# The multiplications of the heads with their reciprocals on GpSimd instead of VectorE, and a new order of the slots

## What was changed

The function `normalise_heads` moves from the VectorE block to the GpSimd block, with its waits and its semaphore. In GpSimd's order it stands among its other operations: the low parts of the probabilities (two after the second `S` of slots 1, 3, 4, 5 and 7), the additions of the rotation and `rstd`. The order of the words in all slots and the table of the banks are new. The sets of words of a step stay as they were.

```diff
--- before.py
+++ after.py
@@ -58,19 +58,19 @@
 
 
 SLOTS = [
-    "s4 s5 s6 S0 xT0 un m mul0 mul1 S1 qt2 xT0 qt2 m m qt2 m qt2 m m",
-    "un s7 S0 m ql2 mT1 qkv02 S1 s8 m qkv12 m m m m",
-    "m s9 un s10 S0 s11 recip1 S1 m qt3 qt3 qkv00 m m ql3 mT2 qt3 qt3 m m qkv10",
-    "S0 m s12 m kt0 s13 m un S1 m m m mul2 mul3",
-    "yT0 s14 kt0 kt0 un kt0 m m m yT0 s15 S0 S1 kl0 yT0 m m m mT3",
-    "un S0 qt0 m qt0 yT0 qt0 m stats qt0 m m ql0 S1 zT0 zT0 m recip0 m qkv01",
-    "S0 rstd m s0 s1 S1 m s2 m s3 un qkv11 m m qt1 qt1 m mT0",
-    "qt1 qt1 S0 un m ql1 m m m m norm S1 m",
+    "s4 S0 xT0 s5 s6 xT0 mul0 S1 mul1 m un m m qt2 qt2 qt2 m qt2 m s7 m",
+    "un ql2 S0 m mT1 qkv02 S1 m s8 qkv12 m m m m",
+    "m s9 s10 S0 recip1 m S1 s11 m un qkv00 qt3 ql3 qt3 qt3 m qt3 m mT2 m",
+    "qkv10 m m S0 m S1 s12 s13 m kt0 mul2 m un mul3 kt0 m",
+    "kt0 kt0 yT0 kl0 s14 m m yT0 un m m S0 s15 S1 yT0 m mT3 m",
+    "qt0 un S0 yT0 m stats qt0 qt0 qt0 S1 zT0 m ql0 m m recip0 zT0 qkv01 m m",
+    "s0 rstd S0 m s1 m m m s2 m s3 S1 m un qt1 qkv11 mT0 qt1",
+    "un qt1 qt1 m ql1 S0 m m m m norm S1 m",
 ]
 
 
 
-BANKS = "3012021201230231302312302303120312"
+BANKS = "1023023201230231031322302130130231"
 
 
 def parsed(slots):
@@ -526,11 +526,22 @@
                 pool.tensor_tensor(qk_rot[:, ch, 8 * n:8 * n + heads, :], rot_a[k % 2][:, 0:heads, :],
                                    rot_b[k % 2][:, 0:heads, :], ALU.add).then_inc(rot_ready, 1)
 
+            def normalise_heads(st, quarter, batch):
+
+                half, two = quarter // 2, slice(2 * quarter, 2 * quarter + 2)
+                own = slice(quarter % 2 * 2, quarter % 2 * 2 + 2)
+                if quarter % 2 == 0:
+                    pool.wait_ge(second_in[half], st.count(16, 16, batch))
+                    pool.wait_ge(recip_in[half], st.count(32, 32, batch))
+                pool.tensor_tensor(o_t[:, two, :], o_un[:, half, 0, own, :], o_t[:, two, :], ALU.mult).then_inc(o_t_ready, 1)
+
             def step(st):
                 for s in range(TAIL_SLOTS if st.tail else PAIRS):
                     for place, w in slot_order(st, s):
                         if w[0] == "rstd":
                             rsqrt(st.count(1, 1, 2))
+                        if w[0] == "mul":
+                            normalise_heads(st, w[1], -1)
                         if w == ("scores", 1) and s in SPLIT_PAIRS:
                             for jc in range(C):
                                 pool.wait_ge(probs_ready, st.count(16, 2 * s + jc + 1))
@@ -803,15 +814,6 @@
                 dve.wait_ge(sums_in[half], st.count(16, 16, batch))
                 dve.reciprocal(recip[:, :], sums[:, :]).then_inc(recip_ready, 1)
 
-            def normalise_heads(st, quarter, batch):
-
-                half, two = quarter // 2, slice(2 * quarter, 2 * quarter + 2)
-                own = slice(quarter % 2 * 2, quarter % 2 * 2 + 2)
-                if quarter % 2 == 0:
-                    dve.wait_ge(second_in[half], st.count(16, 16, batch))
-                    dve.wait_ge(recip_in[half], st.count(32, 32, batch))
-                dve.tensor_tensor(o_t[:, two, :], o_un[:, half, 0, own, :], o_t[:, two, :], ALU.mult).then_inc(o_t_ready, 1)
-
             def gate(n):
 
                 if n == 0:
@@ -877,8 +879,6 @@
                             normalise_tokens(st.count(1, 1, 2), 0 if st.number == B - 2 else st.batch(2))
                         elif w[0] == "recip":
                             reciprocals(st, w[1], -w[1])
-                        elif w[0] == "mul":
-                            normalise_heads(st, w[1], -1)
                         elif w[0] == "kl":
                             k_low(st)
                         elif w[0] == "ql":
```

## What the kernel has to compute

```python
def reference(x, Wq, Wkv, Wo, bo, w1, b1, w2, b2, c, wmod):   # x 16x256x128, c 16x128, inputs float32
    mod = (_silu(c) @ wmod).reshape(16, 6, 1, -1)
    sa, ca, ga, sb, cb, gb = (mod[:, 0], mod[:, 1], mod[:, 2], mod[:, 3], mod[:, 4], mod[:, 5])
    ga = (2 * (ga >= 0) - 1) * jnp.maximum(jnp.abs(ga), 0.25)       # gb in the same way
    h = _layernorm(x, axis=-1) * (1 + ca) + sa
    x = x + ga * attn(h)
    h = _layernorm(x, axis=-1) * (1 + cb) + sb
    return x + gb * ffn(h)

def attn(x):    # 16 heads of 64, 4 heads of keys and values
    q = (x @ Wq).reshape(b, n, 16, 64).transpose(0, 2, 1, 3)
    kv = (x @ Wkv).reshape(b, n, 8, 64)
    k, v = kv[:, :, :4].transpose(0, 2, 1, 3), kv[:, :, 4:].transpose(0, 2, 1, 3)
    q = q * cos + _rotate_half(q) * sin;  k = k * cos + _rotate_half(k) * sin
    k, v = jnp.repeat(k, 4, axis=1), jnp.repeat(v, 4, axis=1)
    attn = softmax(jnp.einsum('bhid,bhjd->bhij', q, k) * 64 ** -0.5)
    out = jnp.einsum('bhij,bhjd->bhid', attn, v)
    return out.transpose(0, 2, 1, 3).reshape(b, n, 1024) @ Wo + bo

def ffn(x):     # weights become mean(|w|) of their row times sign(w)
    return gelu(x @ binarize(w1).T + b1, approximate=False) @ binarize(w2).T + b2
```

## Where the time went without the edit

| | whole run | 113 to 533 us (12 steps of the loop) |
|---|---|---|
| span, us | 654.2 | 420.0 |
| PE busy, us | 622.2 | 416.32 |
| PE weight loads, us | 448.0 | 295.19 |
| DVE busy, us | 552.2 | 376.84 |
| ACT busy, us | 502.9 | 337.36 |
| POOL busy, us | 335.8 | 242.98 |
| granted clock of TensorE | 0.997 | 1.00 |

### Profiler output for the unedited kernel

One profiled execution on the slowest core, in us unless ns is written; L12 is line 12 of the kernel. 1 busy time (PEld: TensorE's weight loads), 2 busy tenths in 40 slices (PEclk: granted clock), 3 DMA queues, 4 the chain that ended last, 5 costly groups with the idle time before them and its releaser, 6 DMA issues.

```text
span 654.2 us, 11739 instructions
## 1 busy us (share of the span) xinstructions
PE 622.2 (95%) x3029; PEld 448.0 (68%) x3029; DVE 552.2 (84%) x1097; ACT 502.9 (77%) x1018; POOL 335.8 (51%) x301
## 2 busy tenths in 40 slices
PE   4799999999999999999999999999999999988997
PEld 3556676767676767667676767676767667556896
DVE  5888989798989999888989898989988888676672
ACT  3478878888878777878878888878787878758685
POOL 1437465646474655646465646474655646342120
PEclk9999999999999999999999999999999999989999
DMA  8213332332233333233332332333333233321211
GB/s 234 64 26 82 78 82 57 74 85 66 70 82 81 82 82 82 68 80 81 79 78 56 75 85 65 70 82 81 82 82 83 70 82 80 83 66 23 69 42 48
DMA packets 48472, 49.60 MB, mean 76 GB/s; under 512 B 15152, under 2 KB 41792, under 8 KB 48448
## 3 DMA queue, kind: packets, MB, share of 16 engines
q1 hardware_dynamic: 48448, 49.32, 32.4%
HBM read 21.24 MB, written 2.36 MB: 36 GB/s over the span
## 4 chain that ended last, share of the span: by engine, by line
PE 74%; DVE 10%; issue 6%; ACT 5%; DMA 3%; POOL 1%; SPq 1%; DVEq 0%; ACTq 0%
PE o_ps L1034 15%; PE o_ps L1024 8%; PE unit_ps L977 8%; PE unit_ps L986 7%; PE score_ps L1007 6%; PE score_ps L1005 6%; PE unit_ps L966 5%; PE unit_ps L953 3%; PE unit_ps L954 3%; PE unit_ps L955 3%; PE o_ps L1090 3%; DVE xn L707 3%; DVE w_all L769 2%; DVE q_hilo L798 2%; ACT q_hilo L598 2%
## 5 line engine op out<-in xcount | busy, mean ns | idle before, releaser
L537 POOL TENSOR_TENSOR probs_lo<-probs,probs_hi 128x512 fp32r<-128x512 f32 x160 | 209.7, 1323 | 78.9 <-ACT probs_hi L662 77.2
L526 POOL TENSOR_TENSOR qk_rot<-rot_a,rot_b 128x512 f32<-128x512 f32 (+1 forms) x96 | 105.5, 1099 | 179.2 <-DVE rot_b L761 179.1
L659 ACT ACTIVATE probs<-score_ps 128x512 f32<-128x512 f32 x256 | 152.3, 595 | 51.3 <-PE score_ps L1007 46.8
L769 DVE TENSOR_REDUCE w_all<-unit_ps 128x2 f32<-128x512 f32 x256 | 162.8, 682 | 3.9 <-PE unit_ps L977 2.8
L1005 PE MATMUL score_ps<-q_hilo,k_hi 128*128 128x512 f32 x256 | 111.0, 433 | 1.2 <-ACT probs_hi L662 0.7
L798 DVE TENSOR_TENSOR q_hilo<-unit_ps,q_hilo 64x512 fp32r<-64x512 f32 x128 | 88.2, 689 | 26.9 <-ACT q_hilo L598 22.6
L977 PEld LDWEIGHTS unit_ps<-k_hi,q_hilo 128*128 128x128 f32 x512 | 84.9, 191 | 32.8 <-issue 9.8
L977 PE MATMUL unit_ps<-k_hi,q_hilo 128*128 128x256 f32 x512 | 102.1, 306 | 3.9 <-DVE q_hilo L798 2.3
L1007 PE MATMUL score_ps<-q_him_all,k_lo 65*128 65x512 f32 x256 | 101.8, 398 | 0.0
L1024 PE MATMUL o_ps<-probs,v_whole 128*65 128x512 f32 x192 | 96.4, 597 | 0.0
L662 ACT ACTIVATE probs_hi<-score_ps 128x512 fp32r<-128x512 f32 x160 | 94.9, 593 | 0.0
(11 more groups left out here) (106 smaller groups left out, 958.9 us busy)
## 6 DMA issues: line engine op xcount, KB each, us to landing
q_him_all<-q_hilo SPq DMA_DIRECT2D x128, 128.0 KB
o_t<-recip_rows SPq DMA_DIRECT2D x64, 256.0 KB, 3.9
o_un<-o_un SPq DMA_DIRECT2D x32, 256.0 KB, 2.9
out_x<-w_all SPq DMA_DIRECT2D x16, 128.0 KB, 1.8
xa<-in_L_attn_x SPq DMA_DIRECT2D x3, 640.0 KB, 7.4
q_him_all<-neg_max_t SPq DMA_DIRECT2D x64, 4.0 KB
w_all<-in_L_attn_Wq SPq DMA_DIRECT2D x1, 512.0 KB, 5.3
w_sb<-in_L_ffn_w SPq DMA_DIRECT2D x2, 256.0 KB, 3.1
```

What stands on the lines that cost most here:

```text
L526: pool.tensor_tensor(qk_rot[:, ch, 8 * n:8 * n + heads, :], rot_a[k % 2][:, 0:heads, :], rot_b[k % 2][:, 0:heads, :], ALU.add).then_inc(ro ...
L537: pool.tensor_tensor(probs_lo[s % 2][:, jc, :, :], probs[s % 2][:, jc, :, :], probs_hi[s % 2][:, jc, :, :].bitcast(F32), ALU.subtract).the ...
L659: ins = act.activation(probs[s % 2][:, jc, :, :].rearrange("p h i -> p (h i)"), score_ps[jc][:, :], ACT.Exp, scale=SCALE)
L769: dve.tensor_reduce(neg_max[u[1] // 4][:, first:first + C], ps[:, :].rearrange("p (c j) -> p c j", c=C), AX.X, ALU.max, negate=True).then_ ...
```

## Expected

The prediction took TensorE to set the pace, with at most about 1.0 us of holes in a 35.0 us step. From 653.8 us it took 5.6 (0.4 over 14 steps) and added 1.2 for the last step: 649.4 us, range 642 to 656.

## Timing with the edit

New time over old: 1.0081, so slower.

The changed kernel takes 658.67 us, the median of 6 runs (657.98 to 660.55), against 653.69 us for the kernel before (median of 6). The ratio is 1.0081, 95% interval 1.0059 to 1.0103: slower by 0.8%, where 649.4 us had been forecast.

The account below looks back on a forecast made before the run.

Parts of the forecast that it names:

- TensorE sets the pace: In the repeated step of 35.0 us, TensorE's work sums to 34.0 us, so at most about 1.0 us is waiting.
- a good third of the holes: In each step, taking 5 us off VectorE closes 0.4 us of TensorE's 1.0 us of holes; 5.6 us over 14 steps.
- the multiplications fit on GpSimd: In each step GpSimd gains four operations of 1.3 us, 5.2 us in all, and is busy 25.4 of 35 us.
- the last step would be 1.2 us longer: In the last step two multiplications, 0.6 us slower each on GpSimd, give back 1.2 us.
- The strongest way to slower: Third and fourth multiplications end some 3 us later on in-order GpSimd; TensorE waits 0.7 us in 14 steps: 663 us; slower 0.18.

## Looking back

### Why the prediction was wrong

**The main cause.** The changed kernel is slower because its new order of slots lets TensorE reach the transposes of the normalised tokens before VectorE has them: it stands idle there for some 0.8 us in each step of 35.4 us, where the kernel before lost 0.20 us there and 0.43 us at one other place that the new order closed. With the normalisation taken 1 slot earlier on VectorE, and nothing else changed, the changed kernel took 646.8 us in place of 658.7. With two score units put back ahead of these transposes, as they stood before the change, it took 652.7 us: that alone is worth 5.9 us, more than the 5.0 us that the change lost. Beside this, TensorE's small holes ahead of the score units grew from 0.15 to 0.34 us a step; no run isolates why.

**Why the tokens are late.** The second of the two normalising operations takes 1.43 us and not 0.34, because a GpSimd operation of 1.27 us (a low part of the probabilities) runs beside it, and it ends 0.08 us after that one. With those low parts cut to 16 of 512 columns, VectorE's order untouched, both operations took 0.64 us together and the kernel 647.0 us. The kernel before has the same slow operation. Its order hid all but 0.20 us of it at the transposes, and the maxima that follow it on VectorE came late in turn, which is the hole of 0.43 us at the other place: the earlier normalisation closed both. In the changed kernel ScalarE also copies a product (`un`, 309.19 us) ahead of the queries' high parts that start this chain at 309.66; that part was read from the trace and not tried by itself.

**That TensorE sets the pace and has about 1 us of holes in a step** was right. The forecast had 34.0 us of TensorE work in a step of 35.0; summed matmul by matmul it is 34.1 us, and idle time of 0.92 us. The 34.1 us held in all eight kernels.

**The step that failed: that freeing VectorE would close a good third of the holes, 0.4 us a step.** The holes grew, from 0.92 to 1.31 us. The larger ones were not due to how full VectorE was, but to single results that came late in its in-order queue. The work did leave VectorE (busy time in 420 us fell from 376.84 to 339.56 us), and it came back as waiting: VectorE's maxima now wait 15.5 us for score units, where all their idle time was 0.8 us before. The kernel before with only the normalisation earlier, its multiplications still on VectorE, took 647.7 us, within 1 us of the changed kernel with the same edit, and had 0.42 us of holes a step against 0.44. So the room on VectorE bought at most that 1 us there, and the gain lay in the place of one word. What the last 0.4 us of holes are due to stays open.

**The new order was treated as neutral.** The forecast costed the move and gave the order no term, though it moved two score units, 0.47 us of TensorE's work, from before the two transposes to between them, which the diff shows. The forecast had itself listed the normalised tokens among the results that end the holes, and did not ask what stood ahead of them in the new order.

**That the multiplications fit on GpSimd** was right in size: 1.34 us each against 1.3 forecast, GpSimd busy 294.69 us of 420, 24.8 us a step against 25.4. That the last step would be 1.2 us longer was not borne out: from the start of the last batch's first scaling to the end it is 129.8 us after and 130.6 before.

**The strongest way to slower** named late multiplications, 0.7 us a step. In the changed kernel TensorE's weight loads wait for them 1.6 us in 12 steps, 0.13 us a step, so the loss has another source. The move does have a price, and the new order hides it: with the old order and the multiplications on GpSimd the kernel took 663.7 us, 10 us more than before. There one reason is that VectorE's `h_lo` (the low part of the scaled tokens), 0.43 us long, takes 1.02 us beside them, with 0.40 us a step of new holes behind it; another 0.20 us lies ahead of the products with Wo, which read the multiplications. No run separates the two. And the new order with the multiplications on VectorE took 699.6 us, as two of them take 3.40 us beside GpSimd's low parts and TensorE then stands for 2.0 us a step.

### What to carry to other kernels

When TensorE is within 3% of full, as here, taking work off another engine need not gain anything by itself: list TensorE's holes by place, and for each ask which single result ends it, what stands ahead of that result in its engine's queue, and how much TensorE work stands ahead of the reader. After a reordering, count that last quantity again for each late result; here 0.47 us of it was worth 5.9 us. And look for a VectorE operation whose longest time is several times its shortest: try it where GpSimd idles before moving anything to GpSimd.

### What the runs showed of the hardware

A GpSimd operation beside them held some VectorE operations until that operation had ended, and others not at all. The held ones read and write SBUF: the normalisation of 128x128 (0.34 us alone, 1.43 beside), `h_lo` of 128x256 (0.43 us; 1.02 with the old order and the multiplications on GpSimd), the multiplication of 128x512 (0.68 us; up to 1.79 with the new order and the multiplications on VectorE, and up to 1.77 in the kernel before, whose mean of 1.04 us is a mixture of both). Even the `tensor_scalar` of 128x2 that makes `var_eps`, 0.17 us alone, takes 1.07 us at 299.62 us of the changed kernel, beside a low part that began at 299.38. In this order they end 0.08, 0.28, 0.55 and 0.03 us after the GpSimd operation. The queries' low part, which has one operand in PSUM, took 0.69 us in every kernel, and the maxima, which read PSUM, 0.68. One line for the multiplications where they stayed on VectorE in the new order, with their shortest, median and longest time in ns:

```profile
L813 DVE TENSOR_TENSOR o_t<-o_un,o_t x44: 682/689/1793, 120.9 to 523.7; 128x512 f32<-128x512 f32 x44
```

The Trainium skill says in "SBUF — State Buffer", section "Who interferes with whom", that VectorE and GpSimd share a pair of SBUF ports under an exclusive lock, that a VectorE operation with two SBUF inputs, or one like `tensor_scalar` in a two-port mode, contends for it, and that whichever issues first keeps it for its whole instruction. The trace of the new order with the multiplications on VectorE agrees: a low part runs from 346.35 to 347.63 us, and a multiplication recorded from 346.47 ends at 348.18, 0.55 us behind it; the next low part, recorded from 347.59, takes 1.73 us and not 1.28, so GpSimd waits as well. For the normalisation the trace shows the wait but not who was first: it is recorded from 311.97 us, 0.07 us before the GpSimd operation that it then outlasts by 0.08. It also says that an operation with at most one SBUF input outside these modes does not contend, and the 0.69 us of the queries' low part agrees (at 310.26 us of the changed kernel two of them run beside a GpSimd addition that begins at 310.28).

The Trainium skill says in "Perfetto Trace Analysis", section "Identifying the Most-Contended Engine", that the busy share of matmuls is no good measure of how full TensorE is. Here too: it was 416.32 us of 420 before and 412.41 after, 99% and 98%, while the idle time between starts was 0.92 and 1.31 us of a step, 2.6% and 3.7%. Only the distances between starts showed which kernel was faster and by how much.
